# Second-layer products of a routed feed-forward block: waits for each product's own inputs, a signal for each bank, and another order of the products

**Profile.** How to read it: one execution, slowest core, us unless ns; L and a number is a source line. 1 busy time by engine, 2 the same in 40 slices (tenths; PEclk the granted TensorE clock), 3 DMA queues, 4 the chain that set the end, 5 groups by cost and what they waited for, 6 DMA issues and landing times.

```text
span 1463.6 us, 28889 instructions
## 1 busy us (share of the span) xinstructions
PE 1382.0 (94%) x10618; PEld 965.9 (66%) x10618; DVE 1073.7 (73%) x2276; ACT 820.2 (56%) x1659; POOL 471.7 (32%) x501
## 2 busy tenths in 40 slices
PE   3896999999999999999999999999999999998997
PEld 3564677675867667676766767676676758675665
DVE  3676777786877778786877868687777868776754
ACT  2264756557374655748465564837565573744542
POOL 4110424243242414324242423414252332423132
PEclk9998999999999999999999999999999999999998
DMA  9212011020201101020201102020110202010000
GB/s 283 54 55 61 5 33 39 14 57 8 63 7 34 40 21 49 11 63 5 50 24 29 40 14 61 6 54 19 34 37 15 59 8 55 15 34 19 2 16 15
DMA packets 67517, 55.05 MB, mean 38 GB/s; under 512 B 27216, under 2 KB 63888, under 8 KB 67376
## 3 DMA queue, kind: packets, MB, share of 16 engines
q1 hardware_dynamic: 50800, 35.76, 9.9%
q10 hardware_dynamic: 15360, 13.25, 3.2%
q0 software_dynamic: 1216, 4.20, 0.9%
HBM read 23.84 MB, written 8.62 MB: 22 GB/s over the span
## 4 chain that ended last, share of the span: by engine, by line
PE 60%; DVE 19%; issue 9%; ACT 7%; POOL 2%; DMA 2%; ACTq 1%; SPq 0%; DVEq 0%; POOLq 0%
PE H L1137 23%; PE S L1137 17%; PE O L1137 6%; DVE h L1102 5%; PE DN L1137 3%; PE M L1137 3%; ACT probs L737 3%; DVE mx L984 3%; DVE acc L1118 3%; PE S L1275 2%; DVE xn L1043 2%; POOL hs L595 1%; ACT h L798 1%; DMA bv_bc<-in_L_xcond_bkv 1%; DVE xn L1000 1%
## 5 line engine op out<-in xcount | busy, mean ns | idle before, releaser
L595 POOL TENSOR_TENSOR hs<-h,hs 128x512 f16<-128x512 f32 x224 | 259.5, 1158 | 372.9 <-ACT hs L804 371.6
L1137 PE MATMUL H<-nx,w_n 128*128 128x512 f16 x1344 | 328.4, 380 | 7.2 <-DVE h L1102 7.2
L1137 PEld LDWEIGHTS H<-nx,w_n 128*128 128x128 f16 x1344 | 125.6, 98 | 132.2 <-DVE h L1102 17.1
L1102 DVE SCALAR_TENSOR_TENSOR h<-h,H 128x512 f32<-128x512 f32 x224 | 152.1, 679 | 76.2 <-ACT h L798 76.2
L804 ACT ACTIVATE hs<-h 128x512 f16<-128x512 f32 x224 | 140.7, 628 | 107.8 <-DVE h L1102 106.3
L984 DVE TENSOR_REDUCE mx<-S 128x4 f32<-128x480 f32 x256 | 155.4, 648 | 57.6 <-PE S L1275 57.5
L1137 PE MATMUL H<-wt,vw 121*128 121x256 f16 x1344 | 183.7, 272 | 0.0
L1137 PEld LDWEIGHTS H<-wt,vw 121*128 121x128 f16 x1344 | 130.8, 97 | 64.2
L1137 PE MATMUL S<-w_ev,ct 128*120 128x512 f16 (+1 forms) x768 | 161.3, 356 | 3.9 <-DVE vw L1023 0.5
L737 ACT ACTIVATE probs<-S 120x512 f32<-120x512 f32 x256 | 143.5, 594 | 32.4 <-PE S L1297 32.3
L757 ACT ACTIVATE vw<-S 120x512 f16<-120x512 f32 (+1 forms) x128 | 69.8, 545 | 159.5 <-PE S L1137 158.3
(11 more groups left out here) (211 smaller groups left out, 2166.1 us busy)
## 6 DMA issues: line engine op xcount, KB each, us to landing
qst<-feat SPq DMA_DIRECT2D x192, 64.0 KB, 2.0
xin<-in_x ACTq DMA_DIRECT2D x16, 512.0 KB, 4.4
out<-x1k SPq DMA_DIRECT2D x16, 512.0 KB, 2.9
kst<-kvx SPq DMA_DIRECT2D x384, 15.0 KB, 1.8
cin<-in_ctx ACTq DMA_DIRECT2D x16, 240.0 KB, 4.8
hs<-in_L_xcond_e_w POOLq DMA_DIRECT2D x4, 512.0 KB, 8.7
qst<-mth SPq DMA_DIRECT2D x16, 128.0 KB, 3.0
probs<-in_L_xcond_e_w SPq DMA_DIRECT2D x3, 512.0 KB, 12.2
```

Of the source, the lines that this page charges most:

```text
L595: nc.gpsimd.tensor_tensor(hs[:, 1, m, :], h32[:, m % 2, :], hs[:, 0, m, :], ALU.subtract).then_inc(g_hl, 1)
L1102: nc.vector.scalar_tensor_tensor(h32[:, m % 2, :], h32[:, m % 2, :], 1.0, HB[m % 2][:, :], ALU.add, ALU.mult)\
L1137: mm = nc.tensor.matmul(bank, lhsT, rhs, start=first and n == 0, stop=last and n == len(pairs) - 1)
```

**Starting point.**

- time, median of 3: 1467.01 us (1466.23 to 1467.84)
- profiled execution: its time, its span: 1465.43 us, 1463.6 us
- TensorE busy: 1382.0 us, 94% of the span
- VectorE busy: 1073.7 us, 73%
- ScalarE busy: 820.2 us, 56%
- GpSimd busy: 471.7 us, 32%
- mean granted TensorE clock: 0.99 of full speed
- chain of waits that ended last, by engine: PE 60%, DVE 19%, issue 9%, ACT 7%

**Reference program.**

```python
x = cross_attention(x, ctx, cond)                      # 16 heads, 120 keys
nx = layer_norm(x); evidence = softmax(nx Wq k^T / 16) v
combined = concatenate([nx, evidence, anchor])
router_probs = softmax(combined @ router_W + router_b)             # 3 experts
h = silu(einsum('btc,ecr->bter', combined, e_w1) + e_b1)           # 3 x 512 hidden units
expert_out = einsum('bter,erh->bteh', h, e_w2) + e_b2
routed = sum(expert_out * router_probs[..., None], axis=-2)
g = sigmoid(silu(combined @ gate_w1 + gate_b1) @ gate_w2 + gate_b2) # 256 hidden units
x = x + g * (routed @ out_w + out_b)
```

**Patch.** The second-layer products of tile 0 wait, expert by expert, for the low parts of the four hidden chunks that each one reads, and for the evictions of the hidden banks that they write to, where before one wait for all 14 low parts stood ahead of the tile. The signal `pe_l2` is raised twice a tile, after each bank, where before it came once, after the gate. In tiles 1 to 3 the third expert and the gate (one bank) are computed before the first two experts (the other bank). VectorE's combination adds the third expert's term ahead of those of the first two, and in tiles 1 to 3 begins after the first of the two signals and waits for the second ahead of the first expert's term.

```diff
--- before.py
+++ after.py
@@ -591,7 +591,7 @@
             def h_lo(j, m):
                 due(pool, a_hh, j, HC, m + 1)
                 if m == 0:
-                    due(pool, pe_l2, j - 1, TT, TT)
+                    due(pool, pe_l2, j - 1, 2 * TT, 2 * TT)
                 nc.gpsimd.tensor_tensor(hs[:, 1, m, :], h32[:, m % 2, :], hs[:, 0, m, :], ALU.subtract).then_inc(g_hl, 1)
 
             def final_add(j, t):
@@ -800,7 +800,7 @@
             def hidden_hi(j, m):
                 due(act, d_h, j, HC, m + 1)
                 if m == 0:
-                    due(act, pe_l2, j - 1, TT, TT)
+                    due(act, pe_l2, j - 1, 2 * TT, 2 * TT)
                 act.activation(hs[:, 0, m, :], h32[:, m % 2, :], ACT.Copy).then_inc(a_hh, 1)
 
             def bias_base(j, t):
@@ -1104,13 +1104,15 @@
 
             def combine(j, t):
                 a, b = (HB, SB)[t % 2]
-                due(dve, pe_l2, j, TT, t + 1)
+                due(dve, pe_l2, j, 2 * TT, 2 * t + (2 if t == 0 else 1))
                 due(dve, g_out, *((j, TT, t) if t else (j - 1, TT, TT)))
                 nc.vector.scalar_tensor_tensor(gp[:, :], b[:, D:2 * D], SL2, bg2_bc[:, :], ALU.mult, ALU.add).then_inc(d_gp, 1)
                 due(dve, a_base, j, TT, t + 1)
                 terms = [(be_bc[:, 1, :], prh[:, t, 1:2]), (be_bc[:, 2, :], prh[:, t, 2:3]),
-                         (a[:, 0:D], prs[:, t, 0:1]), (a[:, D:2 * D], prs[:, t, 1:2]), (b[:, 0:D], prs[:, t, 2:3])]
+                         (b[:, 0:D], prs[:, t, 2:3]), (a[:, 0:D], prs[:, t, 0:1]), (a[:, D:2 * D], prs[:, t, 1:2])]
                 for n, (value, weight) in enumerate(terms):
+                    if n == 3:
+                        due(dve, pe_l2, j, 2 * TT, 2 * t + 2)
                     if n:
                         due(dve, d_acc, j, 5 * TT, 5 * t + n)
                     elif t:
@@ -1397,17 +1399,32 @@
             def second(j, t):
                 a, b = (HB, SB)[t % 2]
                 cut = slice(t * P, (t + 1) * P)
-                if t == 0:
-                    due(pe, g_hl, j, HC, HC)
                 if t == 1 and not (isinstance(j, int) and j == PAIRS - 1):
                     due(pe, d_vw, j + 1, VWU, VWU)
                 if t >= 2:
                     due(pe, d_acc, j, 5 * TT, 5 * (t - 1))
-                for e in range(E):
-                    bank = (a, a, b)[e][:, (0, D, 0)[e]:(0, D, 0)[e] + D]
-                    product(bank, [(hs[:, c, e * EC + k, cut], w_2[:, d, e * EC + k, :]) for k in range(EC) for c, d in PARTS])
-                product(b[:, D:2 * D], [(hs[:, c, E * EC + k, cut], w_g2[:, d, k, :]) for k in range(KD) for c, d in PARTS])\
-                    .then_inc(pe_l2, 1)
+                def expert(n):
+                    return product((a, a, b)[n][:, (0, D, 0)[n]:(0, D, 0)[n] + D],
+                                   [(hs[:, c, n * EC + k, cut], w_2[:, d, n * EC + k, :]) for k in range(EC) for c, d in PARTS])
+
+                def gate():
+                    return product(b[:, D:2 * D], [(hs[:, c, E * EC + k, cut], w_g2[:, d, k, :]) for k in range(KD)
+                                                   for c, d in PARTS])
+
+                if t == 0:
+                    for n in range(E):
+                        due(pe, g_hl, j, HC, EC * (n + 1))
+                        due(pe, d_h, j, HC, (HC - 1, HC - 1, HC)[n])
+                        mm = expert(n)
+                        if n == 1:
+                            mm.then_inc(pe_l2, 1)
+                    due(pe, g_hl, j, HC, HC)
+                    gate().then_inc(pe_l2, 1)
+                else:
+                    expert(2)
+                    gate().then_inc(pe_l2, 1)
+                    expert(0)
+                    expert(1).then_inc(pe_l2, 1)
 
             all_turns(pe, {"un": unit, "tr1": tr1, "trc": trc, "ctr": ctr, "kv": kv, "g": fold_keys, "q": q, "mxs": row_scores, "mt": maxima,
                            "st": key_scores, "pvn": values, "pvd": values_odd, "wp": project, "vw": keys_ev, "tr2": tr2, "sc2": scores2,
```

**Forecast.** In overlapped turns TensorE has no second-layer gap and VectorE sets the next row phase's start; in the last pair TensorE waits. Savings of 3.8 + 4.7 + 1.9 = 10.4 us gave 1456.8 us, between 1452.8 and 1461.5.

**After the run.** The kernel needs nearly the same time, 0.42% less.

The changed kernel takes 1460.50 us (median of 8, 1458.88 to 1462.55) beside 1466.68 us for the kernel before (median of 8): a ratio of 0.9958, 95% interval 0.9948 to 0.9969, or 6.2 us faster. The profiled executions have spans of 1463.6 and 1458.1 us.

A forecast was written before the change was run, and what follows sets the result against it.

The forecast's parts named there:

- the regular turns: Fifteen turns overlapping two pairs: TensorE gets back 0.25 us each where it waits for VectorE, 3.8 us in all.
- the start of the last pair's second layer: Last pair, tile 0: TensorE's 3.30 us wait for the last low part and 1.4 us of slower products go, 4.7 us.
- The first step: Overlapped turns: VectorE starts tile 3 in its idle 0.83 us; ScalarE's chunk then limits the gain to 0.42 us a turn.
- The end of the last pair: Last tile: the gate's eviction and three of five sums move under the last products, 0.42 + 1.52 = 1.9 us.
- six more waits a pair: Ahead of tile 0's products in 16 pairs: at 0.15 us each, 14.4 us lost, near 1471 us; slower had chance 0.03.
- tiles 1 and 2: Second-layer tiles in the fifteen overlapped turns: nothing expected from the change there.

**Why the prediction was right in its direction and too large in its size.**

The prediction was 1456.8 us, 10.4 us faster, in three terms: 3.8 us from the regular turns, 4.7 us from the start of the last pair's second layer, 1.9 us from its end. (From the 1467.01 us of the kernel before, 10.4 us would give 1456.6.) The kernel became 6.2 us faster (1460.5 us, inside the range of 1452.8 to 1461.5). The range held because the term that carries the gain was sized rightly; the other two brought about a third of their forecast or less.

**The main cause is the finer waits of tile 0 in the last pair**, where each expert's products wait for their own four hidden chunks instead of all 14. With them alone on the kernel before, the ratio was 0.9965 and the last pair 4.87 us shorter; with all of the change but these waits, the ratio was 1.0000 and the 36 products stood 3.30 us again. This term, forecast at 4.7 us, was right, in both its parts: a wait of 3.3 us for the last low part, and 1.4 us for products that run at a lower granted clock after it. The trace of the kernel before had it in two lines: 36 products took 5.50 us where 36 in the next tile took 4.09. The granted clock was 0.63 over the first 3.8 us behind the gap and 1.00 in the changed kernel.

**The regular turns were mis-sized: 0.25 us a turn was forecast and 0.04 us came.** The first step was right. VectorE's combination of tile 3 ends 0.79 us earlier, and its first SiLU 0.39 us, held by ScalarE's tanh of the first chunk, as forecast (0.42). What was missed comes next on VectorE: the first row maximum, for which TensorE's row scores must be there, and these stand behind two hidden chunks in TensorE's order. VectorE waits 0.18 us there, the lead is 0.12 us behind it and 0.10 us at the sixth hidden chunk. TensorE's wait of 0.22 us for VectorE ahead of the sixth hidden chunk, of the kind that the forecast meant to win back, stands in both kernels; the chunk only comes 0.10 us earlier. Another 0.06 us goes where a wait inside the sums makes three of them take 1.59 us instead of 1.52.

That the lead was there and went back in this phase is shown by one move on VectorE in both kernels, which puts the next pair's statistics ahead of the first row maximum, so that work fills the wait: the regular turn then is 83.93 us without the change and 83.65 with it, 0.28 us apart instead of 0.04. That move also saves about 0.2 us of its own in either kernel, since the aggregation no longer stands right behind the statistics that it reads. With the move the lead is 0.39 us at the first SiLU, as without it, but 0.38 at the first row maximum and 0.35 at the sixth hidden chunk. So the wait for the tanh takes 0.4 of the 0.79 us in either case, and what the move brings back is what the wait for the row scores took. To put the row scores ahead of the second hidden chunk gave nothing (84.12 us a turn), as TensorE then stood about 0.3 us ahead of them, by the order of the trace for the sums that read their banks, though the profile names no releaser there.

There was a fault of reading too. TensorE's wait of 0.20 us ahead of the fifth hidden chunk, which set the forecast of 0.25 us, was taken from a turn in which that chunk starts 9.41 us after the first. In twelve of the fourteen other overlapped turns of the kernel before it starts 9.13 or 9.14 us after the first, and in a regular turn of the changed kernel 9.05, so that 0.08 us was to be had there; the turn chosen is the longest of all (84.57 us, median 84.15). A row of a loop must be compared with the same row of other turns before it is multiplied by their number.

**The end of the last pair was mis-sized: 1.9 us was forecast and 0.66 us came.** The sum counted which work moves under TensorE's products, and not what else VectorE waits for. (Its 1.52 us was read from the last three sums, while the first three move; those take as long, 1456.43 to 1457.94.) The gate of each tile goes through one buffer, and GpSimd's residual add must have read the tile before it: in the changed kernel this loop of VectorE and GpSimd takes 4.34 us a tile (from one eviction to the next) beside TensorE's 4.58, and as the first combination only starts after the whole of tile 0, it catches up with 0.24 us a tile only. The last gate was evicted 2.08 us after TensorE began the products behind it (1448.46 to 1450.54). With a gate buffer for each tile of the last pair, in one execution, the combination ended 1.51 us after the last product instead of 2.72, and the last pair took 1.22 us less: with 0.66 us this is the 1.9 us forecast. The kernel before showed the loop as well: VectorE waited 0.70 us for GpSimd ahead of tile 1's gate in each regular turn, as here:

```profile
468.07 0.42 DVE L1109 SCALAR_TENSOR_TENSOR gp<-S,bg_bc 128x256 f32<-128x256 f32 x1 [0.70 <-POOL x1k L600]
```

**That six more waits a pair cost little was right; nothing of them is visible.** With these waits alone the regular turn was 84.13 us, beside 84.15 us without. That tiles 1 and 2 would give nothing in the regular turns was right too, but for the 0.06 us that the split sums cost.

The Trainium skill, "Perfetto Trace Analysis", section "Optimization Strategy", says to find the gaps on the engine that matters and what blocks it. The traces agree for the last pair: its one gap of 3.30 us and what came with it were the gain. In the regular turn the gap of 0.83 us on VectorE was closed, and two others of 0.31 and 0.18 us opened behind it.

**What to carry to other kernels.**

Split a wait for a whole layer into the waits that each consumer needs where nothing runs beside it, at the tail of a pipeline, and count the slower products behind the gap as well as the gap. Before a lead of one engine is counted, follow it through the next two or three things that this engine waits for, buffers included: here 0.79 us became 0.10 us within three steps. Multiply a row of a loop only after the same row of other turns has been read.

**What was not expected of the hardware.**

Two statistics followed right away by the aggregation that reads them hold VectorE 0.84 us from their start to that of the aggregation, beside 0.66 us when a row maximum that does not read them follows. The move that puts other work between the two in every turn, with no work removed, made VectorE's third SiLU of a turn come 0.21 us earlier and the kernel before 0.24% faster (ratio 0.9976, 0.9966 to 0.9985).
